# Edge masks made one sample ahead, two graph query evictions on ScalarE, one subtraction on GpSimd, and new orders of the stages

## What was changed

The three passes over the edges and what follows them are done for the sample after the present one, near the end of VectorE's list, and for the very first sample at the start. The two graph queries are copied out of PSUM with scale and bias by ScalarE instead of VectorE, with the bias scaled once at the start. In the linear attention the query minus its maximum is taken by GpSimd instead of VectorE. The lists of all engines are in a new order; of the three lists only ORDER is shown.

```diff
 ORDER = {
     "PE": '''
-        F:low1 A:v F:low2 L:n2 F:low3 F:low4 A:m0 A:m1 F:sum L:n2b A:m2 A:m3 F:self A:m4 A:x0
-        L:lq A:m5 A:m6 F:gq0 F:gk A:m7 L:lk A:x1 A:e0 A:e1 F:gq1 F:gkt A:e2 A:e3 A:p0 A:e4 F:s0 A:e5 A:p1 A:e6 L:lv
-        A:e7 A:p2 A:p3 L:lkt A:ot F:s1 L:lqt A:yt A:wo F:t0 L:lc A:n1 F:t1 L:ly A:n1b F:pv A:h0 A:h1 F:n0 A:h2 A:h3
-        F:n0b A:w2a0 F:q L:n3b F:k A:w2a1 A:w2b0 A:w2b1 L:lo
+        F:low1 L:n2 F:low2 A:v A:m0 L:n2b F:low3 A:m1 A:m2 F:low4 L:lq A:m3 A:m4 F:sum F:self A:x0 A:m5 L:lk F:gq0
+        A:m6 A:m7 F:gk F:gq1 A:x1 A:e0 F:gkt A:e1 A:e2 F:s0 A:e3 A:p0 A:e4 A:e5 A:p1 L:lv A:e6 A:e7 F:s1 A:p2 A:p3
+        L:lkt A:ot L:lqt F:t0 A:yt L:lc A:wo F:t1 A:n1 F:pv A:n1b L:ly F:n0 A:h0 A:h1 F:n0b A:h2 F:q F:k L:n3b A:h3
+        A:w2a0 A:w2a1 A:w2b0 A:w2b1 L:lo
     '''.split(),
     "DVE": '''
-        F:low1 A:v L:n2 F:low3 L:n2b F:low4 A:m0 A:m1 A:m2 F:sum A:m3 F:self A:m4 A:x0 L:lq A:m5 A:m6 A:m7 F:gq0 A:x1
-        F:gv L:lk F:gq1 F:gk G:adj F:s0 L:lv L:ls F:r0 A:ot F:s1 A:wo F:r1 L:lc A:n1 A:n1b L:ly L:n3b F:pv F:n0 F:n0b
-        F:q F:rq F:k S:cq S:rk S:ck L:tanh A:w2b L:lo
+        F:low1 L:n2 L:n2b A:v A:m0 F:low3 A:m1 A:m2 F:low4 L:lq A:m3 F:sum F:self A:m4 A:x0 A:m5 L:lk A:m6 A:m7 F:gv
+        A:x1 F:gk F:s0 F:r0 L:lv F:s1 A:ot F:r1 L:ls L:lc A:wo A:n1 A:n1b F:pv F:n0 F:n0b L:ly L:n3b F:q F:rq F:k S:cq
+        S:rk S:ck L:tanh G:adj A:w2b L:lo
     '''.split(),
     "ACT": '''
-        F:low2 T:exp L:n2 L:n2b F:gk A:e0 A:e1 L:lq A:e2 A:e3 L:lk A:e4 A:p1 A:e5 A:e6 A:e7 F:s0 A:p3 L:lkt A:yt L:lqt
-        F:s1 F:t0 A:n1 F:t1 A:n1b L:ly T:gelu A:h0 A:h1 T:exp F:n0 F:n0b T:gelu A:h2 A:h3 F:q L:n3b F:rq F:k L:tanh
-        S:rk
+        T:exp L:n2 T:gelu F:low2 L:n2b T:exp L:lq F:gq0 F:gk L:lk F:gq1 A:e0 A:e1 A:e2 A:e3 A:e4 A:p1 A:e5 F:s0 A:e6
+        A:e7 A:p3 L:lkt F:s1 L:lqt A:yt F:t0 F:t1 A:n1 A:n1b F:n0 F:n0b L:ly T:gelu A:h0 A:h1 F:q L:n3b F:rq A:h2 F:k
+        A:h3 S:rk L:tanh
     '''.split(),
     "POOL": '''
-        F:low F:parq L:parl A:para A:xb1 G:r0 L:xb3 A:xb2 G:r1 F:parf
+        F:low L:parl F:parq F:parf D:lq L:xb3 A:para A:xb1 G:r0 G:r1 A:xb2
     '''.split(),
     "SP": '''
-        N:x A:neg0 A:neg1 S:stack L:store N:adj
+        N:adj N:x A:neg0 A:neg1 S:stack L:store
     '''.split(),
 }
...
-        act_gat = progress("act_gat", "kt e0 e1 t0 t1")
-        dve_gat = progress("dve_gat", "zq sf q0 vbd q1 kb kbd m0 a0 x0 d0 s0 r0 m1 a1 x1 d1 s1 r1 o0 o1 x2")
+        act_gat = progress("act_gat", "q0 kt q1 e0 e1 t0 t1")
+        dve_gat = progress("dve_gat", "zq sf vbd kb kbd m0 a0 x0 d0 s0 r0 m1 a1 x1 d1 s1 r1 o0 o1 x2")
...
+            def lin_shift(it, s):
+                q3g = q3[:, :, :].rearrange("p t (h l) -> p (t h) l", l=DH)
+                pool.wait_ge(*dve_lin.at(s, it, "mx"))
+                pool.tensor_tensor(q3g, q3g, mx_l[:, :].unsqueeze(2).to_broadcast([P, 2 * H, DH]), ALU.subtract)\
+                    .then_inc(*pool_q.inc("d"))
...
+            def gat_query(it, s, d, q):
+                if d == 0 and begun(it, s):
+                    act.wait_ge(*pre_dve.at("gbq"))
+                act.wait_ge(*pe_gat.at(s, it, f"q{d}"))
+                for m in range(C):
+                    k = d * C + m
+                    last = act.activation(q[:, m, :], FB[:, 1, m * T:(m + 1) * T], ACT.Identity,
+                                          bias=vec("gbq")[:, k:k + 1], scale=float(DH) ** -0.5)
+                last.then_inc(*act_gat.inc(f"q{d}"))
...
             def lin_exp_q(it, s):
-                act.wait_ge(*dve_lin.at(s, it, "d"))
+                act.wait_ge(*pool_q.at(s, it, "d"))
...
+            dve.tensor_scalar(vec("gbq"), vec("gbq"), float(DH) ** -0.5, None, ALU.mult).then_inc(*pre_dve.inc("gbq"))
...
-            def gat_adj(it, s):
+            def edges(it, s):
...
+            def first_edges(it, s):
+                if begun(it, s):
+                    edges(it, s)
+
+            def next_edges(it, s):
+
+                if s == 0:
+                    edges(it, 1)
+                elif it < PAIRS - 1:
+                    edges(it + 1, 0)
...
-            def gat_query(it, s, d, q):
-                dve.wait_ge(*pe_gat.at(s, it, f"q{d}"))
-                for m in range(C):
-                    k = d * C + m
-                    last = dve.tensor_scalar(q[:, m, :], FB[:, 1, m * T:(m + 1) * T], vec("gbq")[:, k:k + 1],
-                                             float(DH) ** -0.5, ALU.add, ALU.mult)
-                last.then_inc(*dve_gat.inc(f"q{d}"))
...
                 dve.tensor_reduce(mx_l[:, :], q3g, AX, ALU.max).then_inc(*dve_lin.inc("mx"))
-                dve.wait_ge(*dve_lin.at(s, it, "mx"))
-                dve.tensor_tensor(q3g, q3g, mx_l[:, :].unsqueeze(2).to_broadcast([P, 2 * H, DH]), ALU.subtract)\
-                    .then_inc(*dve_lin.inc("d"))
```

More of the change, by code:

```diff
@@ L40 @@
     "PE": '''
[L41 to L45, removed]
+        K:b_low2 F:low1 F:low2 K:b_n2 A:v F:low3 F:low4 F:sum F:self A:m0 A:m1 A:m2 F:gq0 A:m3 A:m4 A:x0 A:m5 F:gk
+        A:m6 F:gq1 A:m7 F:gkt K:b_low3 A:x1 A:e0 A:e1 F:s0 A:e2 A:e3 F:s1 A:p0 K:b_low4 A:e4 A:e5 A:p1 A:e6 A:e7 A:p2
+        K:b_n2b M:mod A:p3 A:ot F:t0 K:b_self K:b_lq K:b_gq0 K:b_lk A:yt A:wo K:b_gv M:modT F:t1 K:b_s0 K:b_lv A:n1
+        F:pv A:n1b K:b_lkt F:n0 K:b_s1 K:b_lqt K:b_t0 A:h0 A:h1 F:n0b A:h2 K:b_lc K:b_t1 F:q F:k K:b_ly K:b_pv A:h3
+        A:w2a0 K:b_n3b K:b_n0 A:w2a1 K:b_lo A:w2b0 A:w2b1 K:b_n0b K:b_q
     '''.split(),
     "DVE": '''
-        F:low1 A:v F:low3 F:low4 G:adj F:sum F:self A:m0 A:m1 F:gq0 A:m2 A:m3 A:m4 A:x0 A:m5 A:m6 A:m7 F:gv F:gq1 A:x1
-        F:gk F:s0 F:r0 F:s1 A:ot F:r1 A:wo A:n1 A:n1b M:mod F:pv F:n0 F:n0b F:q F:rq F:k S:cq S:rk S:ck A:w2b
+        F:low1 F:low3 F:low4 A:v F:sum F:self A:m0 A:m1 A:m2 G:adj0 A:m3 A:m4 A:x0 A:m5 A:m6 F:gv A:m7 F:gk A:x1 F:s0
+        F:r0 F:s1 F:r1 A:ot G:adj A:wo A:n1 A:n1b M:mod F:pv F:n0 F:n0b F:q F:rq F:k S:cq S:rk S:ck A:w2b
     '''.split(),
     "ACT": '''
-        T:gelu F:low2 F:gk T:exp A:e0 A:e1 A:e2 A:e3 A:e4 A:p1 A:e5 M:mod F:s0 A:e6 A:e7 A:p3 F:s1 A:yt F:t0 F:t1 A:n1
-        A:n1b F:n0 F:n0b T:gelu A:h0 A:h1 F:q F:rq A:h2 F:k A:h3 S:rk
+        T:gelu F:low2 F:gq0 F:gk F:gq1 T:exp A:e0 A:e1 A:e2 A:e3 F:s0 A:e4 A:p1 M:mod A:e5 A:e6 A:e7 F:s1 A:p3 F:t0
+        A:yt F:t1 A:n1 A:n1b F:n0 T:gelu A:h0 A:h1 F:n0b A:h2 F:q F:rq F:k A:h3 S:rk
     '''.split(),
     "POOL": '''
-        F:low F:parq A:para A:xb1 G:r0 G:r1 A:xb2 F:parf
+        A:para F:low A:xb1 F:parq G:r0 G:r1 A:xb2 F:parf
     '''.split(),
     "SP": '''
-        A:neg0 N:x N:adj A:neg1 S:stack
+        N:adj A:neg0 N:x A:neg1 S:stack
     '''.split(),
@@ L89 @@
     "PE": '''
[L90 to L94, removed]
+        K:b_low2 L:n2 A:v A:m0 K:b_n2 A:m1 A:m2 A:m3 K:b_low3 L:n2b K:b_low4 K:b_n2b A:m4 A:x0 A:m5 A:m6 L:lq A:m7
+        A:x1 A:e0 A:e1 L:lk K:b_self K:b_lq A:e2 A:e3 A:p0 A:e4 K:b_gq0 K:b_lk A:e5 A:p1 L:lv A:e6 A:e7 A:p2 A:p3
+        K:b_gv A:ot K:b_s0 L:lkt A:yt A:wo K:b_lv L:lqt A:n1 K:b_lkt L:lc K:b_s1 L:ly A:n1b A:h0 K:b_lqt K:b_t0 K:b_lc
+        A:h1 K:b_t1 A:h2 K:b_ly L:n3b K:b_pv A:h3 A:w2a0 K:b_n3b A:w2a1 K:b_n0 K:b_lo L:lo K:b_n0b A:w2b0 A:w2b1 K:b_q
     '''.split(),
     "DVE": '''
-        L:n2 L:n2b A:v A:m0 A:m1 A:m2 A:m3 A:m4 A:x0 A:m5 A:m6 A:m7 A:x1 L:lq L:lk A:ot L:lv L:ls A:wo A:n1 A:n1b L:lc
-        L:ly L:n3b L:tanh A:w2b L:lo
+        L:n2 L:n2b A:v A:m0 A:m1 A:m2 A:m3 A:m4 A:x0 A:m5 A:m6 A:m7 L:lq A:x1 L:lk L:lv L:ls A:ot A:wo A:n1 L:lc A:n1b
+        L:ly L:n3b L:tanh L:lo A:w2b
     '''.split(),
     "ACT": '''
-        T:exp L:n2 L:n2b A:e0 A:e1 A:e2 A:e3 L:lq A:e4 A:p1 A:e5 A:e6 A:e7 L:lk A:p3 A:yt L:lkt L:lqt A:n1 A:n1b
-        T:gelu A:h0 A:h1 T:exp L:ly T:gelu A:h2 A:h3 L:n3b L:tanh
+        T:exp L:n2 L:n2b A:e0 A:e1 L:lq A:e2 A:e3 L:lk A:e4 A:p1 A:e5 A:e6 A:e7 A:p3 A:yt L:lkt L:lqt A:n1 A:n1b L:ly
+        T:gelu A:h0 A:h1 L:n3b L:tanh A:h2 A:h3
     '''.split(),
     "POOL": '''
-        L:parl A:para A:xb1 A:xb2 L:xb3
+        A:para D:lq L:parl L:xb3 A:xb1 A:xb2
     '''.split(),
@@ L369, in build @@
         pool_l = progress("pool_l", "par xb3")
+        pool_q = progress("pool_q", "d")
         pe_low = progress("pe_low", "bb y1 y2 z x1")
@@ L394, in build @@
         act_lin = progress("act_lin", "eq ek kT qT tanh")
-        dve_lin = progress("dve_lin", "q mx d mk nk eb v sm ri rk ctx y s out")
+        dve_lin = progress("dve_lin", "q mx mk nk eb v sm ri rk ctx y s out")
         pre_pe = Once(sem("pre_pe"), "cond h query " + " ".join(f"low{p} turn{p}" for p in range(5)))
         pre_act = Once(sem("pre_act"), "ln rstd sil h " + " ".join(f"low{p}" for p in range(5)))
-        pre_dve = Once(sem("pre_dve"), "stat mv ct c0 c1 s1 s2 sil query gate bout low0 low1 low2 low3 "
+        pre_dve = Once(sem("pre_dve"), "stat mv ct c0 c1 s1 s2 sil query gate bout gbq low0 low1 low2 low3 "
                        "mod mod2 emb scale scale2 g0 g1 g2 g3 g4 g5 e1 e2 a0 b0 a1 b1")
```

(17 more changed lines are left out.)

## What the kernel has to compute

```python
# graph attention, for two directions d
qh = self_feat @ Wq[d].T + bq[d]            # 16 heads of 16
kh = self_feat[:, :20] @ Wk[d].T + bk[d]
aff = einsum('bnhd,bmhd->bnhm', qh, kh) * (1.0 / np.sqrt(dh))
mask = A.sum(-1) > 0                        # A: int edges, 11 per pair (n, m)
aff = where(mask, aff, NEG) + (A @ w_bias + b_bias)
w = softmax(aff, axis=-1)
...
# linear attention
q = softmax((xn @ Wq + bq).reshape(B, T, H, dh), axis=-1)
k = softmax((xn @ Wk + bk).reshape(B, T, H, dh), axis=1)
```

## The kernel as it stood

| what | value |
|---|---|
| median of three runs | 1213.13 us (1210.59 to 1214.96) |
| the profiled execution | 1211.48 us, span 1209.8 us |
| busy: TensorE (PE) | 1099.1 us, 91% |
| busy: VectorE (DVE) | 874.4 us, 72% |
| busy: ScalarE (ACT) | 550.8 us, 46% |
| busy: GpSimd (POOL) | 111.7 us, 9% |
| chain that ended last, shares | DVE 43%, PE 42%, issue 5%, ACT 4%, DMA 3%, POOL 2% |
| GpSimd's pass over PR, 128 x 640 (L603) | 32 times, 1270 ns each |
| mean granted TensorE clock | 0.990 |

### Profiler output for the unedited kernel

The page is one execution under the profiler, slowest core; times in us unless marked ns, Lnnn a source line. Parts: engine busy times, 40 slices in busy tenths (PEclk is TensorE's granted clock), DMA queues, the critical chain, the costliest instruction groups (busy, mean ns, idle before and its releaser), DMA issues.

```text
span 1209.8 us, 19652 instructions
## 1 busy us (share of the span) xinstructions
PE 1099.1 (91%) x7750; PEld 850.0 (70%) x7750; DVE 874.4 (72%) x1744; ACT 550.8 (46%) x930; POOL 111.7 (9%) x213
## 2 busy tenths in 40 slices
PE   5787999999999999999999999999999999999798
PEld 2565767777777867777786767777786777777476
DVE  2558496886959687795959688695968779595533
ACT  2133436264454625355454626445463536446343
POOL 1010101010100101010010101010010101001000
PEclk9899999999999999999999999999999999999899
DMA  9612120405022030403113050402204040301200
GB/s 378 251 45 59 39 50 1 111 2 111 2 60 53 10 103 1 112 1 82 31 41 72 1 111 2 111 2 62 51 12 101 1 111 2 92 12 43 46 9 9
DMA packets 49071, 72.46 MB, mean 60 GB/s; under 512 B 8258, under 2 KB 37586, under 8 KB 48082
## 3 DMA queue, kind: packets, MB, share of 16 engines
q1 hardware_dynamic: 48980, 71.21, 22.0%
HBM read 54.12 MB, written 16.79 MB: 59 GB/s over the span
## 4 chain that ended last, share of the span: by engine, by line
DVE 43%; PE 42%; issue 5%; ACT 4%; DMA 3%; POOL 2%; SPq 1%; DVEq 0%; ACTq 0%; POOLq 0%
PE SS L617 12%; PE VB L617 11%; DVE mx_ L1371 10%; PE FB L617 10%; PE LB L617 4%; DVE S L1291 2%; DVE S L1288 2%; DVE mx_f L1293 2%; DVE sm_f L1300 2%; DVE S L1295 2%; DMA W<-in_low 2%; POOL PR L603 2%; ACT L1110 1%; PE FB L785 1%; DVE bias L1227 1%
## 5 line engine op out<-in xcount | busy, mean ns | idle before, releaser
L617 PE MATMUL SS<-stack 98*128 98x256 bf16 (+1 forms) x1024 | 147.2, 277 | 19.4 <-DMA stack<-scr 7.4
L1371 DVE TENSOR_REDUCE mx_<-SS 128x4 f32<-128x1024 f32 x128 | 150.3, 1217 | 4.1 <-PE SS L617 4.1
L1066 ACT ACTIVATE probs<-SS 128x1024 f32<-128x1024 f32 x128 | 125.8, 1025 | 56.0 <-PE SS L617 56.0
L617 PEld LDWEIGHTS SS<-stack 98*128 98x128 bf16 (+1 forms) x1024 | 93.8, 99 | 67.1 <-DVE mx_ L1371 15.9
L617 PE MATMUL SS<-xm_a,W 128*128 128x256 f32 x512 | 117.3, 382 | 0.1
L617 PE MATMUL VB<-big_a,W 128*128 128x256 f32 x512 | 115.6, 379 | 0.0
L617 PEld LDWEIGHTS SS<-xm_a,W 128*128 128x128 f32 x512 | 94.8, 190 | 17.3 <-issue 5.4
L617 PEld LDWEIGHTS VB<-big_a,W 128*128 128x128 f32 x512 | 96.2, 190 | 12.4
L603 POOL TENSOR_TENSOR PR<-PR,ri_f 128x640 f32<-128x640 f32 x32 | 40.6, 1270 | 552.9 <-DVE ri_f L1302 552.9
L1343 DVE TENSOR_SCALAR big_f<-FB,V 128x256 f32<-128x256 f32 x64 | 27.9, 478 | 67.5 <-PE FB L617 67.5
L1003 ACT ACTIVATE kt<-FB 128x128 f32<-128x128 f32 x16 | 4.4, 277 | 147.9 <-PE FB L617 147.9
(11 more groups left out here) (223 smaller groups left out, 2153.0 us busy)
## 6 DMA issues: line engine op xcount, KB each, us to landing
stack<-scr SPq DMA_DIRECT2D x256, 64.0 KB, 3.2
scr<-part SPq DMA_DIRECT2D x96, 128.0 KB, 1.9
stack<-scr SPq DMA_DIRECT2D x64, 128.0 KB, 3.3
graph<-in_adj SPq DMA_DIRECT2D x16, 440.0 KB, 4.1
W<-in_low SPq DMA_DIRECT2D x2, 2048.0 KB, 19.5
x<-in_x SPq DMA_DIRECT2D x16, 256.0 KB, 4.2
W<-in_w SPq DMA_DIRECT2D x1, 4096.0 KB, 16.9
out_x<-lout SPq DMA_DIRECT2D x16, 256.0 KB, 3.5
```

The lines of the kernel that those rows point to most:

```text
L617: return pe.matmul(out_, lhsT, rhs, start=start, stop=stop)
L1066: act.activation(probs[:, u % 4, :, :].rearrange("p a t -> p (a t)"), SS[:, u % 2, :], ACT.Exp)\
L1371: dve.tensor_reduce(mx2[:, :, 2 * u:2 * u + 2].rearrange("p t k -> p k t"), SS[:, u % 2, :].rearrange("p (k t n) -> p k t n", k=2, t=TT), ...
```

## On the chip

New time over old: 0.9706, so faster.

The changed kernel takes 1176.54 us (median of four, 1173.1 to 1180.12) against 1211.86 us for the kernel before on the same chip (median of four): a ratio of 0.9706, interval 0.9678 to 0.9734, or 35.3 us. The forecast was 1189 us with a range of 1166 to 1212 us.

What follows compares the result with a forecast made beforehand. The prediction took VectorE's unbroken 36.8 us stretch of each 68.95 us period as the bound; of 5.8 us removed, about a third, 1.7 us, returns over 14 periods: 1213 - 24 = 1189 us, range 1166 to 1212 us.

Steps and rivals of the forecast that it cites:

- the reason given: Steady periods: 5.8 us of work taken off VectorE's unbroken 36.8 us stretch of the chain shortens each period by 1.7 us.
- a stretch of 36.8 us: From 501.34 to 538.11 us of a period the chain of waits lies on VectorE; 5.8 us of work leaves it.
- about a third of that: Share of the 5.8 us removed from VectorE's stretch expected to reach the end: an estimate of 1.7 us per period.
- TensorE's short groups wait in turn for VectorE: During VectorE's unbroken stretch, 501.34 to 538.11 us, TensorE's short groups were said to wait for VectorE; no separate size given.
- a ceiling for the gain: TensorE's own work, 64.71 us busy of 69.00, fills the period up to 4.3 us, so not all removed work returns.
- to the end of the period, where VectorE has idle time: Three edge passes, 3 x 1.07 = 3.2 us, leave VectorE's stretch for idle time at the period's end.
- the strongest case against the forecast: Edge passes delay the residual and GpSimd subtracts slower: 0.7 us per period, 1223 us; slower by over 0.3% had chance 0.17.
- 0.69 us was counted: Subtraction of the maximum, moved from VectorE to GpSimd, counted as 0.69 us of the 5.8 us removed.
- 14 periods at 1.7 us: Steady part of the kernel: 14 sample periods, each 1.7 us shorter, giving 24 us in all.
- The start, left as it was in the prediction: The beginning of the program, like its end, was forecast to stay unchanged.

## Review

### Why the prediction was right in its time and wrong in its reason

- **Direction and time.** 1189 us was forecast, 24 us less than before, in a range of 1166 to 1212 us. It became 1176.5 us, 35.3 us less. The time came out in the range by luck in part: the range reached up to the time of the kernel before, and the reason given would have held for the old order of the stages as well, where the same moves made the kernel slower.
- **The main cause.** The change ends the waits of TensorE that came back with every sample. In the steady part a period, from one sample to the next, is TensorE's busy time plus its idle time. The change took the idle time from 4.39 to 2.33 us, 2.06 of the 2.42 us by which the period fell (69.04 to 66.62); the other 0.36 us are busy time, which lay between 64.3 and 65.3 us in all versions that were run, and why it differs is not shown. Two things need each other here. The new order of the stages, in which each engine takes its work, puts groups of another sample where TensorE waited for a handoff, and its three longest waits, 28.7 us in ten periods, are gone; but with the two graph query evictions (copies out of PSUM) left on VectorE, the new order makes TensorE wait 1.28 us per period for an eviction queued behind VectorE's maxima. On ScalarE the eviction starts 0.04 us after its projection ends. The new order with no work moved took 1231.0 us and a period of 69.73 us; the evictions and the subtraction moved in the old order 1214.6 us, no faster than before; the new order with the evictions alone 1195.6 us and a period of 67.77 us. So the evictions were worth 1.96 us per period in the new order, and order and evictions together give 1.27 of the 2.42 us; the other 1.15 us come from the passes that turn a sample's edges into a mask and a bias, and from the subtraction. Each moved stage was tried at one place in each order, so an eviction on VectorE ahead of the maxima stays an open rival to the move to ScalarE. The Trainium skill says in "Perfetto Trace Analysis", section "Optimization Strategies", that the aim is a busy matmul engine and that the engines which block it are the ones to work on. The traces agree: VectorE's 22.5 us less of work in ten periods bought nothing in the old order, where TensorE kept its longest waits.
- **The step that failed.** The prediction took 5.8 us of work (edges, evictions, subtraction) off a stretch of 36.8 us where the chain of waits ran through VectorE without a break, and let about a third of that come back, without regard to where TensorE waits. It read that TensorE's short groups wait in turn for VectorE in this stretch; but TensorE was busy there for 34.7 of 36.8 us, and all the time while the chain lay on the passes over the edges. With this work moved in the old order the kernel became slower, 1233.75 us. TensorE's 94% of busy time in the period was read only as a ceiling for the gain; its idle time was not looked up wait by wait. The waits of before had the answer: in ten periods 14.2 us for GpSimd's normalised scores, 7.6 for the copy in the low-rank layer, 6.9 for the copy ahead of the output projection. With all the work moved in the old order these three still came to 27.5 us of 28.7.
- **The edges' new place.** The prediction moved the passes over the edges "to the end of the period, where VectorE has idle time". That holds in the new order only, where they run while TensorE has 7.07 us of MLP work, and are done 0.6 us after it. In the old order they held up the residual by 1.2 us per period, just as the strongest case against the forecast said, at nearly twice the 0.7 us given there. As a gain they were over-rated: putting them alone back cost 0.55 us per period of the 3.2 us that were moved, a sixth and not a third.
- **The subtraction.** 0.69 us was counted, of which a third would come back; putting it back on VectorE alone cost 0.64 us per period, nearly all. The Trainium skill warns in "Perfetto Trace Analysis", section "Optimizing Scalar/DVE Operations", that GpSimd and VectorE share a read port, so that moving work between the two might not help. Here it helped, though GpSimd takes 1059 ns for it against VectorE's 692.
- **The size.** The prediction's 14 periods at 1.7 us should have been 14 at 2.3: from the second sample's first normalisation pass on GpSimd to the last sample's the profiled executions took 1083.86 - 117.94 = 965.92 us before and 1045.44 - 111.62 = 933.82 us after, 32.1 us less. The start, left as it was in the prediction, gave 117.94 - 111.62 = 6.3 us more; the end nothing (125.9 us in both). That sums to the 38.4 us between the two profiled executions; the medians differ by 35.3. What the start owes to which list was not tried alone, and part of it may be the clock. In both executions TensorE's granted clock was 1.00 (2.4 GHz) over the first 22 us, with TensorE busy for 12.2 and 11.8 us of them, and 0.50 and 0.52 (1.2 GHz) from 26 to 28 us; from 30 to 40 us it was 0.62 before, a mean of the two levels, and 1.00 after. The four executions of the changed kernel took longer as their mean granted clock was lower, 1173.1 us at 0.997 and 1178.6 and 1180.1 us at 0.990, and the profiled one is the fastest of them; the profiled one of the kernel before had 0.990.

### What to carry to other kernels

When the engine with the highest busy share still idles a little in every period, list its idle time by what ended each wait before pricing work on any other engine: here work taken off a neighbour paid nothing where it ended no wait. A new order and a move to another engine can each be worthless or harmful alone and pay together, so forecast them as one: ask which wait the order removes, which new handoff it brings close together, and which engine is free to serve that one at once. Work that is moved "to idle time" needs a hole that is as long as the work and ahead of nothing that others wait for.

### What the runs showed of the hardware

Busy time of TensorE per period stayed within 64.3 to 65.3 us over nine kernels whose periods ran from 66.6 to 70.3 us, at a granted clock of 1.00 (2.4 GHz) in these stretches; the share of busy time was 96.5% at best (64.29 of 66.62 us). GpSimd's subtraction of 128 x 512 took 1.06 us. A pass of VectorE that runs beside one of GpSimd can be slowed: in the kernel before, the addition of the bias to the scores (128 x 640) took 1.15 to 1.32 us in the 16 of 32 cases in which a GpSimd pass overlapped it, and 0.82 to 0.83 us in the other 16. After the change only the first two samples have such an overlap, once each, at 1.32 and 1.33 us, and the other 30 cases took 0.82 to 0.83 us, though GpSimd has more work.
